# Turning the split activations by DMA transposes instead of TensorE transposes in batches 1 to 3 of an attention and two-expert layer

### Which function is being tuned?

```python
def reference(x, ...):                       # x: (4, 1024, 1024) f32
    x = x + _layernorm(attn(_layernorm(x)))  # 8 heads of 16, softmax over 1024 keys, output projection
    x = x + _layernorm(ffn(_layernorm(x)))
    return x

def _L0_ffn_ref(h, gate_w, gate_b, w1, b1, w2, b2):
    # ratio: mean |h| of the rows behind the first 30% over mean |h| of those rows, per batch
    gate_scores = softmax(concat([h, ratio]) @ gate_w + gate_b)
    top_val, top_idx = top_k(gate_scores, 2)          # of 3 experts
    # the two experts of a whole batch are those of its first row
    # expert e: act_e(h @ w1[e] + b1[e]) @ w2[e] + b2[e], 1024 -> 1024 -> 1024
    return sum over i of top_val[..., i] * expert_out[top_idx[:, 0, i], batch]
```

### Which lines change?

For batches 1 to 3 TensorE no longer turns tiles of x and of x1. ScalarE normalises a tile straight into a float16 row buffer (the high plane, still in row layout); VectorE normalises the same tile in place in float32 and writes the remainder into a second row buffer. Then SyncE issues two DMA transposes per tile, one per plane, from the row buffers into `xt` or `ht`. There are two row buffers of each kind, used in turn. The products wait for the transposes' semaphores, the slots of the front and of the experts' input are moved, and the absolute values for the gate are taken from `xres`. Batch 0 keeps the transposes of TensorE.

```diff
@@ beside_plan @@
-        stats=table(front), norm=moved(front, lags[0]), turn=moved(front, lags[1]), high=moved(front, lags[2]),
-        low=moved(front, lags[3]), qk={k: ((n, 0, NPROD),) for n, k in enumerate(qk)}, qk_evac=moved(qk, 1),
+        stats=table(front), high=moved(front, lags[0]), norm=moved(front, lags[0]), low=moved(front, lags[1]),
+        turn=moved(front, lags[2]), qk={k: ((n, 0, NPROD),) for n, k in enumerate(qk)}, qk_evac=moved(qk, 1),
...
-        x1=moved(heads, hlags[3]), x1_fin=moved(heads, hlags[3]), hnorm=table(hidden), hturn=moved(hidden, glags[0]),
-        hhigh=moved(hidden, glags[1]), hlow=moved(hidden, glags[1]), habs=moved(hidden, glags[1]),
+        x1=moved(heads, hlags[3]), x1_fin=moved(heads, hlags[3]), hhigh=table(hidden), hnorm=table(hidden),
+        hlow=moved(hidden, glags[0]), habs=moved(hidden, glags[0]), hturn=moved(hidden, glags[1]),
         gate=moved(hidden, glags[2]), sums=sums, order=sums + 7, onward=onward)
...
-BESIDE = beside_plan(front=(2, 5, 8, 11, 18, 21, 24, 27), lags=(2, 4, 4, 5), qk=(17, 18, 33, 34),
+BESIDE = beside_plan(front=(0, 3, 6, 9, 16, 19, 22, 25), lags=(2, 3, 4), qk=(17, 18, 33, 34),
                      v={19: (0, 1), 20: (2, 3), 35: (4, 5), 36: (6, 7)}, maxima=40, scores=64,
-                     heads=(103, 110, 117, 124, 147, 151, 155, 159), hlags=(2, 3, 5, 6),
-                     hidden=(143, 147, 151, 155, 159, 163, 167, 171), glags=(2, 3, 5), sums=177, onward=182)
+                     heads=(105, 112, 118, 124, 147, 151, 155, 159), hlags=(2, 3, 5, 6),
+                     hidden=(143, 147, 151, 155, 159, 163, 167, 171), glags=(1, 2, 6), sums=178, onward=183)
@@ SyncE @@
+        def turn_x(b, t):
+            sp.wait_ge(front_lo, b * TT + t + 1)
+            if t == 0:
+                sp.wait_ge(gate_done, b)
+                sp.wait_ge(x1_stored[3], b * 32)
+            if t == 4:
+                sp.wait_ge(v_mm, b * TT + 4)
+            for a in range(2):
+                sp.dma_start_transpose(xt[a][:, :, t % 4 * P:(t % 4 + 1) * P], x_row(t, a)).then_inc(x_turned[t], 16)
+
+        def turn_h(b, t):
+            sp.wait_ge(tail_lo, b * TT + t + 1)
+            if t == 0:
+                sp.wait_ge(l1_mm, 2 * b * HALF_JOB)
+            for a in range(2):
+                sp.dma_start_transpose(ht[a][:, :, t * P:(t + 1) * P], hrow[:, t % 2, a, :]).then_inc(h_turned[t], 16)
...
-                if b and s.turn.get(k, TT) + 3 < TT:
-                    load_x(b, s.turn[k] + 3)
+                if b and k in s.turn:
+                    turn_x(b, s.turn[k])
+                    if s.turn[k] + 3 < TT:
+                        load_x(b, s.turn[k] + 3)
...
+                if b and k in s.hturn:
+                    turn_h(b, s.hturn[k])
@@ TensorE @@
-                if n % 2 == 0:
-                    pe.wait_ge(front_lo, b * TT + 4 * half + 4)
+                if n % 2 == 0 and b:
+                    for t in range(4 * half, 4 * half + 4):
+                        pe.wait_ge(x_turned[t], b * 32)
+                elif n % 2 == 0:
+                    pe.wait_ge(front_lo, 4 * half + 4)
...
         def gate_tile(b, t):
-            pe.wait_ge(tail_lo, b * TT + t + 1)
+            if b:
+                pe.wait_ge(h_turned[t], b * 32)
+            else:
+                pe.wait_ge(tail_lo, t + 1)
...
-            if k in s.turn:
-                front_tile(b, s.turn[k])
+            if b == 0 and k in s.turn:
+                front_tile(s.turn[k])
...
-            if k in s.hturn:
-                tail_tile(b, s.hturn[k])
+            if b == 0 and k in s.hturn:
+                tail_tile(s.hturn[k])
@@ ScalarE @@
+        def row_high(b, t):
+            if t == 0:
+                act.wait_ge(gate_done, b)
+            if t >= 2:
+                act.wait_ge(x_turned[t - 2], b * 32)
+            normalise("x", b, t, x_row(t, 0), xa[:, t % 3, :]).then_inc(front_hi, 1)
...
+        def hrow_high(b, t):
             if t == 0:
                 act.wait_ge(x1_done, b * TT + 1)
+                act.wait_ge(pv_done, (b + 1) * STEPS)
             elif t >= 2:
+                act.wait_ge(h_turned[t - 2], b * 32)
+            normalise("x1", b, t, hrow[:, t % 2, 0, :], xres[:, t % 4, :]).then_inc(tail_hi, 1)
@@ VectorE @@
         def front_normal(b, t):
-            dve.wait_ge(rstd_ready["x"], b * TT + t + 1)
+            dve.wait_ge(front_hi, b * TT + t + 1)
             nc.vector.tensor_scalar(xa[:, t % 3, :], xa[:, t % 3, :], mv["x"][:, t, 0:1], rstd["x"][:, t:t + 1],
                                     ALU.subtract, ALU.mult).then_inc(front_norm, 1)
...
+        def row_low(b, t):
+            dve.wait_ge(front_norm, b * TT + t + 1)
+            if t >= 2:
+                dve.wait_ge(x_turned[t - 2], b * 32)
+            nc.vector.tensor_tensor(x_row(t, 1), xa[:, t % 3, :], x_row(t, 0), ALU.subtract).then_inc(front_lo, 1)
...
+        def hrow_normal(b, t):
             dve.wait_ge(tail_hi, b * TT + t + 1)
+            dve.wait_ge(x1_stored[t % 4], b * 32 + (t // 4 + 1) * 16)
+            nc.vector.tensor_scalar(xres[:, t % 4, :], xres[:, t % 4, :], mv["x1"][:, t, 0:1], rstd["x1"][:, t:t + 1],
+                                    ALU.subtract, ALU.mult).then_inc(tail_norm, 1)
+
+        def hrow_low(b, t):
+            dve.wait_ge(tail_norm, b * TT + t + 1)
+            if t >= 2:
+                dve.wait_ge(h_turned[t - 2], b * 32)
+            nc.vector.tensor_tensor(hrow[:, t % 2, 1, :], xres[:, t % 4, :], hrow[:, t % 2, 0, :], ALU.subtract
+                                    ).then_inc(tail_lo, 1)
```

More of the change, by code:

```diff
@@ L224, in program @@
     bo = at("bo", [P, D], F32, r1 + 36 * kb)
+    xrow = [at("xrow0_hi", [P, D], F16, r1 + 40 * kb), at("xrow0_lo", [P, D], F16, r1 + 46 * kb)]
+    xrow_odd = at("xrow1", [P, 2, D], F16, 149 * kb - 512)
+    hrow = at("hrow", [P, 2, 2, D], F16, r1 + 24 * kb)
+    habs = at("habs", [P, D], F16, r1 + 40 * kb)
     place = [201 * kb - 512]
@@ L301, in program @@
     front_lo = sem("front_lo")
+    x_turned = [sem(f"x_turned{t}") for t in range(TT)]
     wqkv_in = sem("wqkv_in")
@@ L338, in program @@
     tail_lo = sem("tail_lo")
+    h_turned = [sem(f"h_turned{t}") for t in range(TT)]
     abs_done = sem("abs_done")
@@ L418, in score_bank @@
         return PAIR[1] if b or i % 2 == 0 else PAIR[0]
-    def turn_bank(b, t):
-        return PAIR[1] if b else EXPERT[0]
     def probs_at(b, i):
@@ L427, in x_tile, with x_row @@
         return xa[:, t % 3, :] if b else xa0[:, t, :]
+    def x_row(t, a):
+        return xrow_odd[:, a, :] if t % 2 else xrow[a][:]
     def x_half(b, half):
@@ L450, in load_x @@
             if t >= 3:
-                sp.wait_ge(front_tp, b * TT + t - 2)
+                sp.wait_ge(front_lo, b * TT + t - 2)
             else:
-                sp.wait_ge(tail_norm, b * TT)
+                sp.wait_ge(tail_norm if b == 1 else tail_lo, b * TT)
+                sp.wait_ge(abs_done, b * TT)
                 sp.wait_ge(x1_stored[t], b * 32)
             sp.dma_start(xa[:, t % 3, :], x_v[b, t]).then_inc(xa_landed[t % 3], 16)
+        def turn_x(b, t):
[13 more added lines that the diff above has]
+                sp.dma_start_transpose(ht[a][:, :, t * P:(t + 1) * P], hrow[:, t % 2, a, :]).then_inc(h_turned[t], 16)
         def load_wqkv(b):
@@ L513, in load_residual @@
             else:
-                sp.wait_ge(tail_norm, b * TT + t - 3)
+                sp.wait_ge(tail_lo if b else tail_norm, b * TT + t - 3)
+                if b:
+                    sp.wait_ge(abs_done, b * TT + t - 3)
                 sp.wait_ge(x1_stored[t % 4], b * 32 + 16)
@@ L695, in finish_stats @@
                                     ).then_inc(rstd_ready[kind], 1)
[L696 to L699, removed]
+            pool.wait_ge(rstd_ready[kind], n)
+            nc.gpsimd.tensor_scalar(shift[kind][:, t:t + 1], mv[kind][:, t, 0:1], rstd[kind][:, t:t + 1], -1.0,
+                                    ALU.mult, ALU.mult).then_inc(shift_ready[kind], 1)
         def residual(b, t):
@@ L767, in _, with front_tile @@
     def _(pe):
-        def front_tile(b, t):
-            pe.wait_ge(front_norm, b * TT + t + 1)
+        def front_tile(t):
+            pe.wait_ge(front_norm, t + 1)
             if t >= 2:
-                pe.wait_ge(front_lo, b * TT + t - 1)
-            elif b:
-                pe.wait_ge(gate_done, b)
+                pe.wait_ge(front_lo, t - 1)
             bank = PAIR[t % 2]
@@ L776, in front_tile @@
             for c in range(DC):
-                last = pe.transpose(dst[:, c, :], x_tile(b, t)[:, c * P:(c + 1) * P], ident[:])
+                last = pe.transpose(dst[:, c, :], xa0[:, t, c * P:(c + 1) * P], ident[:])
             last.then_inc(front_tp, 1)
@@ L929, in output_tile, with tail_tile @@
             last.then_inc(y_mm, 1)
[L931 to L935, removed]
+        def tail_tile(t):
+            pe.wait_ge(tail_norm, t + 1)
+            if t < 2:
                 pe.wait_ge(y_done, 3 + t)
```

(92 more changed lines are left out.)

### What did one profiled run look like?

The page is one execution under the profiler, slowest core; times in us unless marked ns, Lnnn a source line. Parts: engine busy times, 40 slices in busy tenths (PEclk is TensorE's granted clock), DMA queues, the critical chain, the costliest instruction groups (busy, mean ns, idle before and its releaser), DMA issues.

```text
span 2058.3 us, 27120 instructions
## 1 busy us (share of the span) xinstructions
PE 1935.0 (94%) x10944; PEld 843.0 (41%) x10944; DVE 961.6 (47%) x1494; ACT 732.4 (36%) x892; POOL 495.3 (24%) x582
## 2 busy tenths in 40 slices
PE   6678389899999999999999999999999999999998
PEld 4213245333334545533334555533333544444443
DVE  6676644465433554375532654366543353121122
ACT  4168322224453523224454523213454432211211
POOL 7676687200021520000011431000012241000013
PEclk9899599999999999999999999999999999999999
DMA  6762585611222564112122355212121344112323
GB/s 233 255 240 104 205 294 200 221 63 62 75 100 93 177 223 148 67 70 74 63 100 95 123 186 211 63 74 87 69 93 73 123 154 174 63 61 82 143 80 125
DMA packets 93336, 264.88 MB, mean 129 GB/s; under 512 B 11280, under 2 KB 47376, under 8 KB 84496
## 3 DMA queue, kind: packets, MB, share of 16 engines
q1 hardware_dynamic: 93200, 263.06, 35.7%
HBM read 181.10 MB, written 81.92 MB: 128 GB/s over the span
## 4 chain that ended last, share of the span: by engine, by line
PE 78%; DVE 7%; POOL 4%; DMA 4%; ACT 2%; issue 2%; SPq 2%; POOLq 0%; DVEq 0%; ACTq 0%
PE ps L996 29%; PE ps L1007 28%; PE ps L887 6%; PE ps L798 4%; PE ps L873 3%; PE ps L839 3%; POOL xres L704 1%; DVE mpart L1301 1%; PE ps L927 1%; PE ps L814 1%; DMA wst<-in_w 1%; PE ps L942 1%; PE ps L777 1%; DVE mpart L1297 1%; DMA scr_qk<-qks 1%
## 5 line engine op out<-in xcount | busy, mean ns | idle before, releaser
L1007 PE MATMUL ps<-wring,hid 128*128 128x512 f16 x3072 | 701.9, 381 | 6.8 <-DMA wring<-scr_w 6.8
L996 PE MATMUL ps<-ht,wring 128*128 128x512 f16 x3072 | 698.8, 382 | 6.4 <-DMA wring<-scr_w 6.4
L996 PEld LDWEIGHTS ps<-ht,wring 128*128 128x128 f16 x3072 | 294.4, 98 | 384.9 <-issue 60.8
L1007 PEld LDWEIGHTS ps<-wring,hid 128*128 128x128 f16 x3072 | 287.6, 98 | 391.9 <-issue 79.0
L1104 ACT ACTIVATE p<-ps 128x1024 f32<-128x1024 f32 x256 | 259.1, 1026 | 332.5 <-PE ps L873 331.9
L1297 DVE TENSOR_REDUCE mpart<-ps 128x2 f32<-128x1024 f32 x214 | 261.4, 1225 | 202.9 <-PE ps L839 202.1
L1442 DVE TENSOR_TENSOR hid<-act,hid 128x512 f16<-128x512 f32 x128 | 100.0, 781 | 348.7 <-ACT hid L1156 348.3
L1155 ACT ACTIVATE act<-ps,b 128x512 f32<-128x512 f32 x128 | 87.9, 686 | 352.4 <-PE ps L996 352.4
L691 POOL TENSOR_TENSOR vare_y<-mv_y,eps 128x1 f32<-128x1 f32 x32 | 6.1, 192 | 710.8 <-DVE mv_y L1251 710.8
L1461 DVE SCALAR_TENSOR_TENSOR zt<-ps,tvs,zt 128x512 f32<-128x512 f32 x128 | 95.3, 745 | 172.3 <-PE ps L1007 172.3
L887 PE MATMUL ps<-p,v 128*32 128x512 f32 x1024 | 137.0, 608 | 1.2 <-ACT p L1104 1.0
(11 more groups left out here) (140 smaller groups left out, 1581.1 us busy)
## 6 DMA issues: line engine op xcount, KB each, us to landing
wring<-scr_w SPq DMA_DIRECT2D x64, 1024.0 KB, 5.7
scr_w<-wso SPq DMA_DIRECT2D x36, 512.0 KB, 6.5
xa<-in_x SPq DMA_DIRECT2D x32, 512.0 KB, 4.4
xres<-in_x SPq DMA_DIRECT2D x32, 512.0 KB, 4.1
scr_x<-xres SPq DMA_DIRECT2D x32, 512.0 KB, 2.6
scr_z<-zt SPq DMA_DIRECT2D x32, 512.0 KB, 2.9
zt<-scr_z SPq DMA_DIRECT2D x32, 512.0 KB, 4.0
x1b<-scr_x SPq DMA_DIRECT2D x32, 512.0 KB, 3.8
```

Of the source, the lines that this page charges most:

```text
L996: last = pe.matmul(dst, wring[:, slot, c, w, f % 2 * P:(f % 2 + 1) * P], ht[a][:, c, half * BANK:(half + 1) * BANK], start=third == 0 and ...
L1007: last = pe.matmul(dst, hid[a][:, c, t * P:(t + 1) * P], wring[:, 2 * dh:2 * dh + 2, c, w, :], start=c == 0 and i == 0, stop=c == DC - 1 a ...
```

### How fast was the old version?

| | before |
|---|---|
| median of 3 runs | 2061.8 us (2061.07 to 2067.63) |
| profiled execution, its own time | 2060.01 us |
| its span in the profile | 2058.3 us |
| TensorE (PE) busy | 1935.0 us, 94% |
| VectorE (DVE) busy | 961.6 us, 47% |
| ScalarE (ACT) busy | 732.4 us, 36% |
| GpSimd (POOL) busy | 495.3 us, 24% |
| DMA, mean of the span | 129 GB/s |

### What was predicted before the run?

The prediction took TensorE to set the pace, busy 395.39 of 400 us beside the experts. It summed 2061.8 - 49.8 (transposes removed) + 3 (late starts) = 2015 us, range 2004 to 2060 us.

### What happened to the run time?

The kernel needs nearly the same time, 0.39% less.

| | before | after |
|---|---|---|
| median of 7 runs | 2064.64 us (2061.07 to 2068.76) | 2056.46 us (2053.3 to 2061.29) |
| profiled execution, its own time | 2060.01 us | 2061.29 us |
| its span in the profile | 2058.3 us | 2059.5 us |
| TensorE busy | 1935.0 us | 1911.9 us |
| VectorE busy | 961.6 us | 1010.6 us |

The ratio is 0.9961, 95% interval [0.9945, 0.9976]: 0.4% faster, where 2.4% was forecast. The time lies near the upper end of the range that was given, and the gain is a sixth of the forecast one.

A forecast was written before the change was run, and what follows sets the result against it.

The forecast's parts named there:

- The size of the gain, 49.8 us: Beside the experts of batches 0 to 2: 6 x 64 transposes leave TensorE at 0.130 us each, 49.8 us less.
- VectorE and ScalarE have idle time; they add nothing to the end: Beside the experts, both trade PSUM reads for SBUF reads within their idle time, adding nothing to the kernel's time.
- A pair of 4 to 6 us hides: On SyncE's queue: x's pairs come every 5.4 us, buffer reuse or product 7.2 us behind, so such pairs cost nothing.
- 3 us left for late starts: Term added to the kernel's time for late starts of the DMA transposes behind weight loads: 3 us.
- The new gate stands four slots behind its transpose, so part of its wait may go too: At the gate's matmuls, which had waited 9.3 us for the split input: part of that may go, unsized.
- The strongest way to slower, slow transposes: DMA transposes well below plain copies: pairs of 8 us lose 82 us, kernel near 2094 us; slower given 0.16.

### Why was the prediction wrong?

Three stretches carry the account. The front is the first layer of a batch's first expert, beside which x of the next batch is normalised, turned and projected; the tail is the second layer of its second expert, beside which the experts' input of the next batch is made. Beside the front of batch 1 GpSimd also ends the weight splits: it parts the experts' weights, which are loaded and stored for it in pieces of 512 KB, into two float16 parts. Lost time is what a stretch fell short of the 0.87 us that each burst of eight transposes, taken out of it, should give.

**The main cause.** The change took 41.8 us of work from TensorE, the engine that sets the pace, and the kernel became 8 us faster, 2056.5 for 2064.6 us. The rest turned into new waits of TensorE, and into half clock (1.2 GHz for 2.4) behind some of them. The work that replaced the transposes is a longer chain over ScalarE, VectorE, SyncE and the DMA engines, and its ends, or what stands behind it in those queues, are needed by TensorE at fixed places. By the profiles 18.5 us went in the front of batch 1, 10.3 in the fronts of batches 2 and 3, and 16.8 in the three tails. It was not that the transposes turn the data: with plain copies of the same bytes in their place, written in pieces of 256 bytes and landing no sooner (median 3.7 us for both inputs, against 3.3 and 3.5), the kernel took 2064.0 us.

**The size of the gain, 49.8 us, was too high.** It took the busy time of the transposes, 0.130 us each. A burst of eight is over for the next matmul after 0.87 us, 0.109 each, as the last one's time runs under it; 48 x 0.87 = 41.8 us. Without any loss the time would have been about 2023 us.

**"VectorE and ScalarE have idle time; they add nothing to the end" is the step that failed.** An engine with 60% idle time still runs its queue in order. Before, what ScalarE did for x in the front waited for TensorE alone (20.2 us in batch 2's front). Now it normalises x, waits 4.6 us for GpSimd's constants, and the experts' evacuations stand behind that; the loop takes 7.05 us a tile, and TensorE's 24 matmuls take 5.2. With the statistics one slot earlier, and nothing else changed, the kernel took 2049.7 us, and the fronts of batches 2 and 3 came out 11.0 us shorter than before the change and not 3.6. That settles those fronts.

**"A pair of 4 to 6 us hides", with 3 us left for late starts, failed too.** Most pairs were sized well: in batch 2's front one took 783.49 to 788.01 us in the trace, 4.5 us. The page VectorE: DVE Perf Modes of the Trainium skill says, in § The three transpose paths, that the DMA transpose runs at about 90% of the DMA bandwidth. The trace agrees in kind, 3.3 to 4.0 us for a transpose and 3.4 to 4.3 us for a plain copy of 256 KB. But of the 48 pairs nine took 6.2 to 9.3 us from the first issue to the last landing: three in the front of batch 1, four in the tails, two in the fronts of batches 2 and 3. In the front of batch 1 they run beside the loads and stores of the weight splits, for which the prediction left 3 us. With the order mended (statistics earlier, and the constants made by VectorE) TensorE still waited 17.6 us there, now for transposes that took 6.1 us to land in the median (odd tiles), and the kernel took 2050.9 us. With only a quarter of each of the last 21 weight pieces loaded, in the same order, the wait was 6.7 us, the landing 4.5 us, and the kernel took 2029.9 us. So in this stretch the DMA traffic is a limit of its own behind the order; the changed kernel met both. How much of that comes through the transposes alone, and how much through GpSimd getting its pieces sooner, was not parted.

**"The new gate stands four slots behind its transpose, so part of its wait may go too" came out the other way.** The gate's waits rose from 9.3 to 11.0 us, and the output projection waits 7.1 us more; in the tail shown below its operand stood in VectorE's queue behind a wait of 3.4 us for GpSimd's residual. The gate's four slots were taken as 7.2 us. In the trace the gate was reached only 3.3 to 5.7 us behind the issue of the seven pairs that it waited for, as VectorE's rows came late, and these pairs took 5.6 to 7.6 us. Two pairs of one tail, with the gate's matmuls behind them, show both:

```profile
1184.27 2.62 SPq L479 DMA_TRANSPOSE ht<-hrow  x2
DMA to landing us min/median/max: 3.2/3.2/3.2
1188.87 0.75 PE L981 MATMUL ps<-gw,ht 128*128 128x3 f16 x24
```

```profile
1191.91 4.12 SPq L479 DMA_TRANSPOSE ht<-hrow  x2
DMA to landing us min/median/max: 5.5/6.1/6.8
1199.55 0.77 PE L981 MATMUL ps<-gw,ht 128*128 128x3 f16 x24 [2.79 <-DMA ht<-hrow]
```

(From the timelines of SyncE and TensorE; between them the landing of the pair's two transposes.) The first pair took 4.5 us and the gate did not wait, late as the row was. The second was issued 1.1 and 0.7 us behind two transfers of 512 KB, and took 7.6 us. Why the rows are late is read from the timelines alone: VectorE now reads SBUF where it had read PSUM, and takes turns with GpSimd there. VectorE and, under it, GpSimd in that tail:

```profile
1178.29 2.66 DVE L1416 TENSOR_SCALAR xres<-xres,mv_x,rstd_x 128x1024 f32<-128x1024 f32 x1
1180.98 3.26 DVE L1423 TENSOR_TENSOR hrow<-xres,hrow 128x1024 f16<-128x1024 f32 x1
```

```profile
1178.05 2.35 POOL L739 TENSOR_TENSOR zt<-zt,x1b 128x1024 f32<-128x1024 f32 x1
1180.36 2.80 POOL L733 TENSOR_TENSOR xres<-y_a,xres 128x1024 f32<-128x1024 f32 x1
```

The same two VectorE operations have medians of 0.81 and 1.23 us; here each ends 0.6 and 1.1 us behind the GpSimd operation that it ran beside (1180.95 behind 1180.40, 1184.24 behind 1183.16). The page SBUF — State Buffer of the Trainium skill says in § Who interferes with whom that a `tensor_scalar` in a two-port mode, or a VectorE operation with two SBUF inputs, and a GpSimd operation that reads SBUF block one another whole; the trace agrees, with 2.66 and 3.26 us where 0.81 and 1.23 are the medians. No run took this turn-taking, or the traffic in the tails, away. The new waits of the tails also cost clock. Granted clock (the third figure from the right) in that tail, before and after:

```profile
1160.00:1235.00 75.00, 72.01 (x481) 37.10 (x482) 42.65 (x106) 27.77 (x31) 32.37 (x43) 1.00 0.51 181
```

```profile
1160.00:1235.00 75.00, 69.05 (x447) 32.69 (x444) 55.04 (x112) 22.45 (x27) 39.82 (x49) 0.95 0.85 232
```

0.05 of 75 us is 3.8 us that TensorE worked short of its upper level of 2.4 GHz, and the other two tails stand at 0.95 too, for 1.00 and 0.98 before; the stretches at the lower level, 1.2 GHz, follow waits of 1.5 to 2.8 us. That the place of the gate is too early for the longer chain was shown with only the experts' input turned by DMA: 2053.5 us with the gate as the change puts it, 2038.6 us with it two slots later, its waits of 13.6 us gone.

**The strongest way to slower, slow transposes, was half wrong.** It had every pair at 8 us because the transposes run below plain copies. The nine pairs over 6 us came beside the weight splits or within 1.1 us behind the issue of another transfer, and plain copies were no quicker there: beside the weight splits they took 5.0 us to land in the median and 7.0 at most (odd tiles), the transposes 3.7 and 6.7. What ate most of the gain was order in the fronts and tails, and traffic in the front of batch 1 and, by the pairs above, in the tails. That the time still came inside the range, which reached to 2060 us, is due to the range's width: no term of the sum but the 3 us stood for these losses.

**The halves.** With only x turned by DMA the kernel took 2069.9 us (ratio to before 1.0043 [1.0025, 1.0062]), with only the experts' input 2053.5 us (0.9952 [0.9933, 0.9972]). The half that hurts is x.

### What carries over to other kernels?

When work is moved off the busiest engine, follow each wait that it makes into the queue where it now stands, and ask what stands behind it there: a 4.6 us wait on an engine that is mostly idle stopped the busiest one. Size what is removed by the distance from its first instruction to the next other one, not by busy time. And give the consumer of a longer chain a later slot together with the chain: with only the experts' input turned by DMA, two slots for the gate were worth 15 us, twice what the whole change was. No run has all of these mends together.

### What was not expected of the hardware?

A plain copy of 256 KB from SBUF to SBUF, written in pieces of 256 bytes, is no quicker than the DMA transpose of it (medians 3.4 to 4.3 us against 3.3 to 4.0 us). A transpose holds SyncE for 1.2 to 1.3 us where the DMA engines have room, the copy for 0.6 to 0.7 us. Beside the weight splits, with the order mended, a transpose held it for a median of 2.8 us (odd tiles).
